# Weighted sums one step earlier in the attention loop, with GpSimd, VectorE and constant matmuls regrouped

### Which function is being tuned?

```python
x = conv_attention(x)      # x (2, 64, 16, 16): group norm (8 groups), q, k, v = 1x1 convs, 4 heads of 16,
                           # softmax(q.k / 4) over 256 tokens, weighted sum of v, 1x1 conv, + x
t = tokens(x)              # (2, 256, 64)
t = t + layer1(ln(t))      # q, k of 16; attn = softmax(q.k); attn /= 1e-6 + attn.sum(axis=1)
                           # d = xc - xc @ attn; xc + relu(batch_norm(Wt d + bt))
t = t + ffn(ln(t))         # top-1 of 8 experts, 80 slots each:
                           # probs = softmax(x @ gate_w + gate_b); idx = argmax
                           # y = relu(x @ w1[idx] + b1[idx]) @ w2[idx] + b2[idx], times prob, 0 if over 80
out = image(t)
```

### What was edited?

`weighted(i)` moves from step i+3 of TensorE's loop to step i+2; `layer1_weights_2` goes from step 6 to 5 and `layer1_low` from step 7 to 6. The low part of the last score is computed by VectorE alone. The copy of the first image's heads stands before ScalarE's last high part. The value bias matmul goes ahead of the projections, with its DMA on ScalarE's queue. GpSimd computes two weight parts before the first rsqrt, and the fourth only after x2_lo. In the head normalization the reciprocal is multiplied in before the two halves are added. Expert bias 0 goes ahead of the layer 1 exponentials, and the numbers and places of constant matmuls change.

```diff
--- before.py
+++ after.py
@@ -157,7 +157,7 @@
         eth = sb("eth", [P, 3, CPB, NTOK], F16)
         etl = sb("etl", [P, 3, CPB, NTOK], F16)
         rinv = sb("rinv", [P, B, CPB * HEADS])
-        hsum = sb("hsum", [P, B, CPB * HEADS, DH])
+        hw = sb("hw", [P, B, CPB * HEADS, 2 * DH])
         on = sb("on", [P, B, CPB * HEADS, DH])
         otx = sb("otx", [P, B, NTOK])
 
@@ -222,7 +222,7 @@
             bn_step bn_Bs w1_sum w1_cen gwc_ok g16_ok t1_hi t1_lo t1_lo2
             gn_st gn_mv gn_e2 gn_gs gn_step gn_sq gn_ve gn_rs xs_hi xn32_ok xs_ok
             qk_ps qk_m qk_ok qk_ok2 v_ps v_hi v_ok
-            s_ps s_max s_low sT_ps e_ok e_hi e_lo e_lo2 pv_ok rinv_ok hsum_ok on_ok on_T ot_ok pj_in t0T_ok t0_ok
+            s_ps s_max s_low sT_ps e_ok e_hi e_lo e_lo2 pv_ok rinv_ok hw_ok on_ok on_T ot_ok pj_in t0T_ok t0_ok
             ln_st ln_mv ln_ve ln_rs nrm_ok xs1_hi xs1_ok base_ok p1_ps qk1_hi qk1_lo qk1_T qk1_ok p1_ok up_ok
             en_ps en_max en_exp us_r us_ok tr_ps nrc_ok w_ok t1_ok t1_T t1T_ok
             l2_st l2_mv l2_ve l2_rs nrm2_ok x2_ok x2_hi x2_lo lg_ps lg_ok lg_step oh_ok
@@ -232,7 +232,7 @@
         s = {n: sem(n) for n in names}
 
         IDENT16_OK, TRI_OK, SLOTNO_OK, SLOTID_OK, IDBASE_OK, PREFER_OK = range(1, 7)
-        W = (8, 7, 0, 0, 3, 3, 2, 1, 5, 4, 2, 1, 1, 2, 2, 1, 2, 1, 2)
+        W = (8, 6, 0, 0, 4, 3, 2, 1, 3, 4, 2)
         block = ctx.enter_context(nc.Block())
 
         def twice(ap, shape):
@@ -256,14 +256,14 @@
         two = lambda ap: ap.rearrange("p (a n) -> p a n", a=CPB)
 
 
-        elow = lambda i: 192 if i < NI - 3 else 320
+        elow = lambda i: 192 if i < NI - 3 else 320 if i < NI - 1 else CPB * NTOK
         flat = lambda e, i: e[:, i % 3, :, :].rearrange("p m n -> p (m n)")
 
         LB = 7
         VB = 7
         WB = 4
         HB = ((2, 3), (4, 0))
-        EB = ((6, 4), (7, 2))
+        EB = ((6, 4), (7, 0))
         DB = (6, 7)
         YB = (bank[5], bank[1])
 
@@ -288,8 +288,6 @@
                 src = v.rearrange("(p h d) -> p h d", p=HP, h=2).unsqueeze(2).to_broadcast([HP, 2, REP, DH])
                 sp.dma_start(vq[k * HP:(k + 1) * HP], src).then_inc(s["d_vec"], 16)
             sp.dma_start(wvp_n[0:C, :].rearrange("o (r c) -> o r c", r=2), twice(vw, [C, 2, C])).then_inc(s["d_wvp"], 16)
-            sp.dma_start(vbrow[0:1, :].rearrange("o (r c) -> o r c", r=NCH),
-                         row(vb).unsqueeze(1).to_broadcast([1, NCH, C])).then_inc(s["d_vb"], 16)
             sp.wait_ge(s["c_ones"], 4)
             for w, n, r0 in ((a_wq, DH, 0), (a_wk, DH, DH), (a_wt, C, 2 * DH)):
                 sp.dma_start(w1a_n[r0:r0 + n, :].rearrange("o (r c) -> o r c", r=2),
@@ -348,6 +346,7 @@
             g.affine_select(out=eblk[:, :], in_=ones[0:NE, 0:1].to_broadcast([NE, SLOTS]), compare_op=ALU.is_ge, fill=0.0, base=0,
                             pattern=[[1, SLOTS]], channel_multiplier=-CAP).then_inc(s["c_eblk"], 1)
             pool.wait_ge(s["c_eblk"], 1)
+            pool.wait_ge(s["gn_e2"], B)
             g.affine_select(out=eblk[:, :], in_=eblk[:, :], compare_op=ALU.is_ge, fill=0.0, base=CAP - 1,
                             pattern=[[-1, SLOTS]], channel_multiplier=CAP).then_inc(s["c_eblk"], 1)
             pool.wait_ge(s["c_fill"], 1)
@@ -420,16 +419,16 @@
                 pool.wait_ge(s["srow_ok"], 1)
                 g.tensor_scalar(comb[:, e, :], slotrow[:, :], slotid[:, e:e + 1], None, ALU.is_equal).then_inc(s["comb_ok2"], 1)
 
-            for i in range(NI):
+            for i in range(NI - 1):
                 e_low_half(i)
                 if i == 1:
                     layer1_fold()
                 if i == 2:
                     layer1_scaled()
-            gate_parts()
-            rsqrt(0, 0)
             weights_low(0)
             weights_low(1)
+            rsqrt(0, 0)
+            gate_parts()
             rsqrt(0, 1)
             pool.wait_ge(s["qk1_lo"], NCH)
             shifted(0)
@@ -438,6 +437,7 @@
             t1_low()
             rsqrt(1, 0)
             rsqrt(1, 1)
+            pool.wait_ge(s["x2_lo"], 1)
             weights_low(3)
             token_of(6)
             token_of(7)
@@ -454,6 +454,12 @@
                     mm(bank[k][:, :], ones_bf[:, :], ones_bf[:, :].unsqueeze(1).to_broadcast([P, 4, P]), start=True, stop=True,
                        skip_group_check=True)
 
+            def value_bias():
+
+                pe.wait_ge(s["d_vb"], 16)
+                pe.wait_ge(s["c_ones"], 2)
+                mm(bank[LB][:, 0:NCH * C], ones[0:1, :], vbrow[0:1, :], start=True, stop=False, skip_group_check=True)
+
             pe.wait_ge(s["c_ones"], 1)
             keep_warm(W[0], 3)
 
@@ -470,15 +476,12 @@
             nc.tensor.transpose(bank[6][:, 0:2], vecg[:, :], ident[0:2, 0:2]).then_inc(s["vecg_T"], 1)
             pe.wait_ge(s["d_vec"], 32)
             nc.tensor.transpose(bank[2][:, 0:4], vecs[:, :], ident[0:4, 0:4]).then_inc(s["vec_T"], 1)
+            value_bias()
             keep_warm(W[1], 3)
 
             def value_weights():
                 pe.wait_ge(s["d_wvp"], 16)
                 nc.tensor.transpose(bank[1][:, 0:C], wvp_n[0:C, :], ident[0:C, 0:C]).then_inc(s["wvp_T"], 1)
-                pe.wait_ge(s["d_vb"], 16)
-                pe.wait_ge(s["c_ones"], 2)
-                mm(bank[LB][:, 0:NCH * C], ones[0:1, :], vbrow[0:1, :], start=True, stop=False, skip_group_check=True)
-
             def project(b, hp):
 
                 pe.wait_ge(s["xs_ok"], b + 1)
@@ -560,8 +563,10 @@
                     o = (c * HEADS + h) * VW
                     for k, e in enumerate((eth, etl)):
                         for m in range(CPB):
-                            if c == 0 and k == 1:
-                                pe.wait_ge(s[("e_lo", "e_lo2")[m]], i + 1)
+                            if c == 0 and k == 1 and m == 0:
+                                pe.wait_ge(s["e_lo"], i + 1)
+                            if c == 0 and k == 1 and m == 1 and i < NI - 1:
+                                pe.wait_ge(s["e_lo2"], i + 1)
                             last = mm(bank[AB[b]][:, o:o + VW], e[:, i % 3, m, c * P:(c + 1) * P], v16[:, b * CPB + m, h, :],
                                       start=(k + m == 0), stop=(k + m == 2), skip_group_check=True)
                 last.then_inc(s["pv_ok"], 1)
@@ -702,13 +707,13 @@
 
                 pe.wait_ge(s["d_late"], 48)
                 pe.wait_ge(s["c_eblk"], 2)
-                pe.wait_ge(s[("en_exp", "t1_ok")[gr]], (NCH, 1)[gr])
+                pe.wait_ge(s[("e_ok", "t1_ok")[gr]], (NI, 1)[gr])
                 mm(bank[HB[gr][0]][:, 0:SG], b1v[:, 0, :], eblk[:, gr * SG:(gr + 1) * SG], start=True, stop=False,
                    skip_group_check=True)
 
             def numbering():
 
-                pe.wait_ge(s["base_ok"], CPB)
+                pe.wait_ge(s["en_exp"], NCH)
                 pe.wait_ge(s["c_table"], IDBASE_OK)
                 mm(bank[0][:, 0:NCH * NE], ident16[:, :], idbase[:, :, :].rearrange("p a e -> p (a e)"), start=True, stop=False,
                    skip_group_check=True)
@@ -772,7 +777,12 @@
             scores(0)
             scores_T(0)
             values()
-            for step in range(NI):
+            scores(1)
+            keep_warm(2, 3)
+            shift(0)
+            scores_T(1)
+            project(1, 0)
+            for step in range(1, NI):
                 if step == 1:
                     shift(1)
                 if step + 1 < NI:
@@ -782,8 +792,6 @@
                     project(1, 1)
                 if step != 1:
                     shift(step)
-                if step == 0:
-                    project(1, 0)
                 if step == 2:
                     layer1_weights()
                     project_low()
@@ -791,24 +799,25 @@
                     keep_warm(1, 4)
                 if step in (6, 7):
                     keep_warm(1, 0)
-                if step == 6:
+                if step == 5:
                     layer1_weights_2()
+                if step == 3:
+                    weighted(0)
                 if step >= 3:
-                    weighted(step - 3)
-            keep_warm(2, 1)
-            weighted(NI - 3)
+                    weighted(step - 2)
             keep_warm(1, 1)
             heads_T(0)
+            keep_warm(1, 1)
             weighted(NI - 2)
             keep_warm(1, 1)
             out_proj(0)
+            out_proj_T(0)
             weighted(NI - 1)
-            out_proj_T(0)
             keep_warm(2, 1)
             heads_T(1)
             keep_warm(1, 3)
+            out_proj(1)
             layer1_proj(0)
-            out_proj(1)
             out_proj_T(1)
             keep_warm(W[5], 3)
             layer1_qkT(0)
@@ -816,6 +825,7 @@
             layer1_proj(1)
             keep_warm(W[6], 3)
             energy(0)
+            expert_bias(0)
             keep_warm(W[8], 3)
             layer1_qkT(1)
             keep_warm(W[9], 3)
@@ -826,19 +836,18 @@
             offsets(0)
```

(39 more changed lines are left out.)

### What does the profiler show before the change?

How to read it: one execution, slowest core, us unless ns; L and a number is a source line. 1 busy time by engine, 2 the same in 40 slices (tenths; PEclk the granted TensorE clock), 3 DMA queues, 4 the chain that set the end, 5 groups by cost and what they waited for, 6 DMA issues and landing times.

```text
span 63.1 us, 1438 instructions
## 1 busy us (share of the span) xinstructions
PE 53.0 (84%) x459; PEld 32.7 (52%) x459; DVE 44.8 (71%) x182; ACT 34.7 (55%) x88; POOL 26.7 (42%) x53
## 2 busy tenths in 40 slices
PE   3994829999989999788894999967999999999900
PEld 1332407375457776458271443844532679999700
DVE  4356977496997798975869663899699824985800
ACT  0633266639999776597471659933893065332120
POOL 5994400000429997447299165007307039600000
PEclk9999999999999999999999999999975555999999
DMA  0321110059999000000000000000000000000011
GB/s 0 105 47 57 27 26 1 11 119 247 208 180 269 0 0 0 0 5 0 0 10 0 0 0 5 0 0 0 0 0 0 5 0 10 0 0 10 0 35 48
DMA packets 3613, 2.25 MB, mean 36 GB/s; under 512 B 1164, under 2 KB 3604, under 8 KB 3605
## 3 DMA queue, kind: packets, MB, share of 16 engines
q1 hardware_dynamic: 3316, 2.09, 15.9%
q10 hardware_dynamic: 288, 0.07, 0.5%
HBM read 2.02 MB, written 0.13 MB: 34 GB/s over the span
## 4 chain that ended last, share of the span: by engine, by line
PE 44%; DVE 16%; issue 10%; POOL 10%; ACT 9%; DMA 5%; POOLq 0%; DVEq 0%
PE bank L454 9%; POOL etl L363 5%; DMA xd<-in_x_dram 5%; PE bank L746 4%; PE bank L721 4%; ACT qkm L904 3%; PE bank L735 3%; PE bank L762 3%; PE bank L673 3%; PE bank L706 2%; ACT e L925 2%; PE bank L867 2%; DVE lve L1233 2%; PE bank L491 2%; PE bank L862 2%
## 5 line engine op out<-in xcount | busy, mean ns | idle before, releaser
L454 PE MATMUL bank<-ones_bf 128*128 128x512 bf16 x54 | 17.9, 429 | 1.1 <-DVE ones_bf L1092 1.1
L363 POOL TENSOR_TENSOR etl<-e,eth 128x320 f16<-128x320 f32 (+1 forms) x8 | 6.2, 786 | 12.4 <-ACT eth L931 12.4
L454 PEld LDWEIGHTS bank<-ones_bf 128*128 128x128 bf16 x54 | 4.9, 104 | 6.1 <-issue 3.0
L1168 DVE TENSOR_REDUCE nmax<-bank 128x2 f32<-128x512 f32 x8 | 5.5, 690 | 2.3 <-PE bank L521 2.2
L925 ACT ACTIVATE e<-bank 128x512 f32<-128x512 f32 x8 | 4.8, 601 | 2.9 <-PE bank L544 2.4
L414 POOL TENSOR_TENSOR w<-w,w 128x512 f16<-128x512 f32 x4 | 4.6, 1152 | 2.7 <-ACT w L1025 2.7
L931 ACT ACTIVATE eth<-e 128x512 f16<-128x512 f32 x8 | 4.9, 630 | 0.0
L421 POOL TENSOR_SCALAR comb<-slotrow,slotid 80x512 f16<-80x512 f16 x2 | 3.3, 1640 | 2.8 <-ACT slotrow L1003 2.8
L904 ACT ACTIVATE qkm<-bank,mcols,lomask 128x256 f16<-128x256 f32 x8 | 4.1, 569 | 0.6 <-PE bank L491 0.6
L1179 DVE TENSOR_TENSOR etl<-e,eth 128x192 f16<-128x192 f32 (+1 forms) x8 | 3.5, 436 | 0.3 <-ACT eth L931 0.3
L368 POOL TENSOR_TENSOR lrs<-lve,mhalf 128x2 f32<-128x2 f32 x4 | 2.9, 718 | 2.0 <-DVE lve L1233 1.8
(11 more groups left out here) (218 smaller groups left out, 130.4 us busy)
## 6 DMA issues: line engine op xcount, KB each, us to landing
w<-in_L_ffn_w_dram SPq DMA_DIRECT2D x3, 512.0 KB, 6.9
xd<-in_x_dram SPq DMA_DIRECT2D x2, 128.0 KB, 3.0
out_dram<-osb SPq DMA_DIRECT2D x2, 64.0 KB, 2.0
wqk_n<-in_L_conv_qw_dram ACTq DMA_DIRECT2D x1, 32.0 KB, 2.2
wqk_n<-in_L_conv_kw_dram ACTq DMA_DIRECT2D x1, 32.0 KB, 2.5
wvp_n<-in_L_conv_vw_dram SPq DMA_DIRECT2D x1, 32.0 KB, 2.3
w1a_n<-in_L_attn_Wt_dram SPq DMA_DIRECT2D x1, 32.0 KB, 2.1
vecg<-in_L_conv_gn_w_dram SPq DMA_DIRECT2D x1, 0.5 KB
```

Source lines behind the costliest of these rows:

```text
L363: g.tensor_tensor(flat(etl, i)[:, z], flat(e32, i)[:, z], flat(eth, i)[:, z], ALU.subtract).then_inc(s["e_lo2"], 1)
L454: mm(bank[k][:, :], ones_bf[:, :], ones_bf[:, :].unsqueeze(1).to_broadcast([P, 4, P]), start=True, stop=True, skip_group_check=True)
L1168: v.tensor_reduce(nmax[:, i, :], two(bank[SBANK[i % 2]][:, :]), AX, ALU.max, negate=True).then_inc(s["s_max"], 1)
```

### How long did it take before?

| | |
|---|---|
| time, two runs | 64.85 and 73.45 us (median 69.15) |
| the profiled execution | 64.85 us, span 63.1 us, mean granted clock 0.946 |
| TensorE busy | 53.0 us (84%) |
| VectorE busy | 44.8 us (71%) |
| ScalarE busy | 34.7 us (55%) |
| GpSimd busy | 26.7 us (42%) |

### Did it help?

The edit cost 4.0% of the run time.

The changed kernel is slower: 68.87 us median (67.16 to 69.05, 11 runs) against 66.53 us for the kernel before in the same sessions (64.79 to 73.45, 10 runs). The ratio of undisturbed runs is 1.040, with a 95% interval of 1.034 to 1.046. Executions of one kernel fall into groups some per cent apart, and each such ratio compares only the quickest group of either kernel, the undisturbed runs. The profiled execution took 68.87 us, span 67.1 us. Steps, scores and sums are numbered from 0, so the second score is score 1.

What follows compares the result with a forecast made beforehand. TensorE sets the pace before and in the score loop; VectorE's eight masks bind the dispatch if the clock holds. Loop and middle gain 0.1 us, the clock 0.6: 64.85 - 0.7 = 64.15, rounded to 64.2 us, range 62.7 to 67.5.

Steps and rivals of the forecast that it cites:

- way to the other side: Whole kernel: later sums and splits cost 1.5 us, nothing back, clock falls as before or one stretch more; 66.4 us.
- the size of the loop: Score loop: earlier sums meet GpSimd's late piece, layer-1 matmuls meet late bnd; last scores about 0.5 us later.
- The weight splits ahead of the first rsqrt: After the loop: two GpSimd splits (2.25 us) cost the first image about 0.5 us, return 0.8 us at the second variance.
- The clock: Dispatch and experts: constant matmuls fill TensorE's idle, clock holds, expert layers about 1.2 us sooner; half a chance, counted 0.6 us.
- The opening: Ahead of the scores: value bias matmul leaves the opening chain, one constant matmul is added; 0.3 us gained.

### Why was the prediction wrong?

It gave 64.2 us, in a range of 62.7 to 67.5, and leaned to faster. The change took 68.87 us median against 66.53; by the undisturbed runs it is slower by a ratio of 1.040 (1.034 to 1.046). The forecast also started from 64.85 us, which turned out to be among the quickest of ten executions of the kernel before. Its way to the other side, 66.4 us, allowed 1.5 us for later sums and weight splits together; the loop alone lost 2.38 us.

**The main cause.** Moved one step earlier, the weighted sums stand in TensorE's program before the low parts (etl) that VectorE and GpSimd compute for them exist. In the two profiled executions the stretch from the second score to the last sum grew from 16.80 to 19.18 us, and what follows it changed by 0.03 us in sum. The waits of the sums' matmuls for etl grew from 0.4 to 1.8 us. In the kernel before, moving the sums alone lengthened that stretch by 1.66 us, gave 1.9 us of such waits, and the whole kernel was slower by a ratio of 1.043 (1.029 to 1.057), of which the loop's 1.66 us make up more than half; the rest lies behind the loop, with a longer half clock. Putting both the sums and the layer-1 weight matmuls of the changed kernel back returned 1.51 of the 2.38 us (17.67 us). Scores, the subtraction of the row maximum and sums follow one another in TensorE's program, so each wait of a sum delays the next scores, the next row maximum on VectorE and the next exponential: the last scores started 12.26 us behind the second instead of 9.91.

**The step that failed: the size of the loop.** The prediction saw that the early sum of score 2 would meet GpSimd's late piece, and that bnd (a scaled constant for the layer-1 matmuls, made by GpSimd) would be late for step 5. It priced all of it at 0.5 us, as the delay of the last scores (scores and sums are numbered 0 to 7). The last scores came 2.35 us later and the loop lost 2.38 us. Its price covers about the first wait, 0.60 us ahead of that sum's matmul. It left out the sum of score 4, where the matmuls waited 1.0 us more: VectorE's low part of it (at 28.85 us) stands behind the copies of constants (0.84 us of them from 26.89 us) and the last row maximum (28.12 us), and TensorE went on at 29.26 us. It also left out that a low part of VectorE took 0.88 us beside GpSimd's own piece (25.39 to 26.18 us), where pieces of that size took 0.35 and 0.36 us without one. When the kernel before had its sums moved and VectorE computed 448 of the 512 columns of the low part of score 2, only 0.23 us of the 1.66 came back, and sums 3 and 4 still waited 0.66 and 0.41 us. So GpSimd's one late piece does not explain the loss; at a distance of two steps several sums come too early.

The second part of that step is the layer-1 weight matmuls, moved to step 5. With only the sums of the changed kernel put back, the loop kept 1.51 of its 2.38 us, now with 0.6 us of waiting for w1s (the scaled layer-1 weights, from GpSimd); with those matmuls put back as well, it kept 0.87. The two moves hide in each other: taking the sums back returns 0.87 us from the changed kernel, while adding their move to the kernel before costs 1.66. With both back, 0.53 us stays between the last score and the last sum, where the copy of the heads stands ahead of ScalarE's last high part and VectorE computes the last low part alone; no run took either of these back by itself. The other 0.34 us lies ahead of the last score, and its cause stays open.

**The weight splits ahead of the first rsqrt: right mechanism, nearly no gain.** The prediction let GpSimd's splits cost the first image 0.5 us and give 0.8 us back at the second image's variance, 0.3 us in sum. The operation of the second variance fell from 0.94 to 0.17 us, but the first p1s (a layer-1 projection scaled by the rsqrt) came 3.10 us after the last sum instead of 2.41, so the cost was 0.69 us. At the second p1s, 5.80 us after the last sum instead of 5.87, 0.07 us was left. The head normalization in this stretch was changed too, and no run took the two apart.

The Trainium skill (SBUF — State Buffer, "Who interferes with whom") says that GpSimd and VectorE share a port pair as an exclusive lock, and that a VectorE instruction with two SBUF inputs contends with a GpSimd instruction that reads SBUF. By that rule the trace agrees: GpSimd's piece started first (25.39 us), and VectorE's low part beside it (25.51 us) took 0.88 us and reached 0.2 us beyond GpSimd's.

**The clock: right direction, little of it left in the time.** Constant matmuls in TensorE's idle time were to keep the clock up and bring the experts 1.2 us sooner, at half a chance. In windows of 2 us around the fall:

| | granted clock, each 2 us |
|---|---|
| before, 46 to 54 us | 0.63, 0.50, 0.50, 0.66 |
| after, 52 to 60 us | 1.00, 0.54, 0.61, 1.00 |

With the share missing to 1.00 counted as time at half clock, that is 6.8 us before and 3.4 us after. TensorE's idle ahead of the transposes of layer 1's result (t1_T) fell from 1.16 to 0.50 us, and the clock held through routing and the first dispatch. Yet the part from the first mask to the end became only 0.17 us shorter. In the changed kernel TensorE stands idle between the first dispatch matmul and the others, waiting for VectorE's masks, and the clock falls just behind that idle time:

```profile
52.08 1.19 POOL L413 TENSOR_TENSOR w<-w,w 128x512 f16<-128x512 f32 x1 [3.00 <-ACT w L1037]
...
52.38 0.10 PEld L726 LDWEIGHTS bank<-disp,x2t 128*128 128x128 f16 x1 [0.60 <-issue]
...
53.48 0.52 PEld L726 LDWEIGHTS bank<-disp,x2t 128*128 128x128 f16 x3 [1.01 <-issue]
...
55.48 2.28 PE L740 MATMUL bank<-xbuf,w 128*128 128x80 f16 x32
```

The masks took 2.69 us there, no less than the 2.46 of before, and one of the eight took 1.19 us, to the end of GpSimd's weight split beside it, where the median mask took 0.29. The first expert layer, 2.28 us against 2.12, still ran in the stretch with the lower clock. So the clock was returned over work that masks bound, and was lost where TensorE bound.

The split beside the masks is the work of the change, which lets GpSimd's fourth split wait for x2_lo. In all four traces with that order the masks took 2.69 us. In three of the four with the old order the split had ended when the masks began, and they took 1.79 us; the profiled execution of before, with 2.46 us, is the exception. The prediction had no term for this.

The runs with other edits ahead of the last sum have the same code behind it, so there are four traces of either kind:

| code behind the last sum | half clock there, us | last sum to end, us |
|---|---|---|
| as before | 6.8, 10.2, 10.2, 10.2 | 30.82, 32.31, 32.18, 32.01 |
| as changed | 3.4, 3.4, 6.8, 6.8 | 30.79, 30.56, 31.64, 31.53 |

The changed code has the shorter half clock, and its traces with 3.4 us of it are 0.7 to 1.1 us shorter than those with 6.8. At an equal 6.8 us it is 0.7 to 0.8 us slower than the old code. This points to a clock term of about the forecast size, most of which other edits behind the loop, the split beside the masks among them, took back; no run took these edits apart, and only one trace of the old code has 6.8 us. By the means of four (31.83 and 31.13 us) the code behind the loop gained 0.7 us; with so few executions that is an estimate.

**The opening: not settled, with signs of a loss.** The value bias matmul's leaving the chain ahead of the scores was to gain 0.3 us. In the profiled executions the second score started at 14.57 us in the changed kernel against 12.90. Among all the traces, the five with the changed opening started it at 11.96, 12.95, 13.04, 14.35 and 14.57 us, the three with the old one at 12.32, 12.37 and 12.90. The eight projection matmuls took 1.05 us in the one at 11.96 and in all three old ones, and 1.89 to 1.92 us in the other four. So one execution shows the gain, by 0.4 us against the two quickest old ones, and four show slow matmuls that no trace of the old opening has. With only the opening's matmuls moved the ratio was 1.015 (0.999 to 1.031). Eight traces are too few to say that the changed opening brings the slow case; it stays open.

### What carries over to other kernels?

Before a consumer is moved earlier on an in-order engine, compare for every step the end of its latest input with the new slot, and do it again with the delays that the first misses cause: the first sum that came too early cost 0.6 us of waiting, the loop 1.7. Work that is put ahead of the old wait may itself be waiting for something; here the layer-1 matmuls in step 5 hid in the waits of the sums and showed 0.6 us as soon as the sums were put back. Price a clock gain only over the stretch where the engine with that clock sets the end: halving the half-clock time (6.8 to 3.4 us) shortened the part with the masks and the experts by only 0.17 us in the profiled executions, while a weight split had come to lie beside the masks.

### What did the runs show of the hardware?

The pace of TensorE's constant matmuls in the opening differs between executions, and the granted clock of the rows does not always tell it. In the changed kernel, and then in the changed kernel with only its sums put back in their old steps, the same six matmuls took 2.74 and 1.47 us, at a granted clock of 1.00 in both:

```profile
7.63 2.74 PE L454 MATMUL bank<-ones_bf 128*128 128x512 bf16 x6
```

```profile
7.03 1.47 PE L454 MATMUL bank<-ones_bf 128*128 128x512 bf16 x6
```

The weight loads of the slow ones are 0.43 us apart (8.45, 8.88, 9.31 us). The eight projection matmuls behind them took 1.91 and 1.05 us. With the opening moved alone the projection matmuls were as slow, 1.89 us, and there the row does show it, at a granted clock of 0.54:

```profile
9.17:11.06 1.89, 1.89 (x10) 1.14 (x8) 0.98 (x3) 1.02 (x2) 0.00 (x0) 0.54 0.00 1
```

The Trainium skill (TensorE: Matmul & The Clock Gate, "Wait — 56ns, not 53.3ns?") gives 426.7 ns from start to start for 512 columns at 1.2 GHz and 215.7 at 2.4 GHz; by that the trace's 0.43 us is the lower level. The same page ("Seeing it yourself") says that recorded clock events have been observed to be unreliable, which fits a granted clock of 1.00 over the slow matmuls of the changed kernel. So in an opening the durations of equal matmuls are to be read beside the clock row.

The half clock also came at different places of almost the same program: at about 46.5 us before, at about 54 us after, and in the loop at about 25 us with the layer-1 work alone put back. In the first two TensorE's weight loads had idled ahead of it, 1.16 us that ended at 42.97 us and 1.01 us that ended at 53.48 us. What decides how long it lasts (3.4, 6.8 or 10.2 us behind the loop in the eight traces) the runs do not show.
